# Dealing the peak units of an attention block to its three places in twos

**Profiler page.** One profiled execution on the slowest core, in us unless ns is written; L12 is line 12 of the kernel. 1 busy time (PEld: TensorE's weight loads), 2 busy tenths in 40 slices (PEclk: granted clock), 3 DMA queues, 4 the chain that ended last, 5 costly groups with the idle time before them and its releaser, 6 DMA issues. The chain is left out here.

```text
span 568.0 us, 11075 instructions; the slowest of 8 cores (563.3 to 568.0 us)
## 1 busy us (share of the span) xinstructions
PE 499.3 (88%) x4124; PEld 199.3 (35%) x4124; DVE 453.5 (80%) x1194; ACT 331.3 (58%) x420; POOL 50.6 (9%) x106
## 2 busy tenths in 40 slices
PE   0969997897899999999999999999998998787995
PEld 0545765232323222322222222222223223326774
DVE  3387274986899999999999999999999982517773
ACT  1165533564457676686777677687787878580111
POOL 1720000200010100030000000000000001202220
PEclk9979999577889999999999999999999999998999
DMA  7228841062003400001513000000000003402001
GB/s 202 94 87 209 187 149 37 1 94 59 20 20 58 76 20 20 2 18 32 82 48 104 2 1 1 2 1 3 2 1 2 1 0 96 148 2 76 10 21 48
DMA packets 29160, 28.91 MB, mean 51 GB/s; under 512 B 3505, under 2 KB 28338, under 8 KB 29106
## 3 DMA queue, kind: packets, MB, share of 16 engines
q1 hardware_dynamic: 26626, 24.26, 18.0%
q10 hardware_dynamic: 1840, 1.84, 1.1%
q0 software_dynamic: 640, 2.10, 1.0%
HBM read 16.52 MB, written 11.54 MB: 49 GB/s over the span
## 5 line engine op out<-in xcount | busy, mean ns | idle before, releaser
L1317 ACT ACTIVATE prob<-score 128x1024 f32<-128x1024 f32 (+3 forms) x320 | 271.7, 897 | 124.3 <-PE score L1188 69.2
L1342 DVE TENSOR_REDUCE pmax<-slot 128x1 f32<-128x512 f32 x384 | 239.4, 682 | 7.7 <-PE slot L1153 7.4
L1153 PE MATMUL slot<-kst,qst 64*128 64x512 f16 (+3 forms) x640 | 188.7, 368 | 25.3 <-DVE pmax L1337 7.2
L1181 PE MATMUL score<-qst,kst 64*128 64x512 f16 (+3 forms) x640 | 151.5, 356 | 2.5 <-ACT prob L1317 2.1
L1204 PE MATMUL acc<-prob,val 128*17 128x512 f32 (+3 forms) x1280 | 151.9, 547 | 0.2 <-ACT yraw L1298 0.2
L1153 PEld LDWEIGHTS slot<-kst,qst 64*128 64x128 f16 x640 | 50.4, 95 | 207.3 <-DVE pmax L1342 126.0
L1337 DVE CUSTOM_DVE_ANT_0 sums<-slot,mask_qk 128x256 bf16<-128x256 f32 (+3 forms) x256 | 111.0, 485 | 5.3 <-PE slot L1153 2.8
L1181 PEld LDWEIGHTS score<-qst,kst 64*128 64x128 f16 x640 | 38.2, 95 | 22.9 <-ACT prob L1317 11.5
L1188 PE MATMUL score<-mask_kq,pick 64*128 64x64 f16 x512 | 44.5, 196 | 0.0
L1188 PEld LDWEIGHTS score<-mask_kq,pick 64*128 64x128 f16 x512 | 34.8, 99 | 11.4 <-issue 1.6
L1204 PEld LDWEIGHTS acc<-prob,val 128*17 128x17 f32 x1280 | 21.6, 96 | 36.5 <-issue 31.7
(11 more groups left out here) (158 smaller groups left out, 367.3 us busy)
## 6 DMA issues: line engine op xcount, KB each, us to landing
kst<-k_scratch SPq DMA_DIRECT2D x24, 128.0 KB, 4.4
qst<-q_scratch SPq DMA_DIRECT2D x24, 128.0 KB, 6.3
x_all<-x_in SPq DMA_DIRECT2D x4, 512.0 KB, 10.6
xn_scratch<-xn SPq DMA_DIRECT2D x4, 512.0 KB, 6.3
q_scratch<-part SPq DMA_DIRECT2D x8, 256.0 KB, 3.9
k_scratch<-part SPq DMA_DIRECT2D x8, 256.0 KB, 3.2
y_scratch<-yt POOLq DMA_DIRECT2D x8, 256.0 KB, 2.3
earlier_yraw<-y_scratch SPq DMA_DIRECT2D x4, 512.0 KB, 4.3
```

The costliest lines, as they stand in the source:

```text
L1153: last = nc.tensor.matmul(slot[w % SLOTS][:, at:at + wd], qst[c % BUFS][rows_of(h), column(n, h), P * i:P * (i + 1)], kst[seg][rows_of(h), ...
L1181: last = nc.tensor.matmul(score[half][:, e, 0:wd], keys, qst[c % BUFS][rows_of(h), column(n, h), t0:CH], start=True, stop=not diag)
L1317: nc.scalar.activation(prob[(2 * b + half) % (2 * PROBS)][:, :, 0:wd], score[half][:, :, 0:wd], ACT.Exp, scale=by).then_inc(exp_done, 1)
L1342: last = nc.vector.tensor_reduce(dst, src, AX.X, ALU.max)
```

**Starting point.**

| What | Value |
|---|---|
| measured time, median of 3 | 570.07 us |
| profiled execution, its own time | 569.67 us |
| its span, slowest core | 568.0 us (cores 563.3 to 568.0) |
| mean granted TensorE clock by core | 0.955 to 0.963 |
| PE (matmul) busy | 499.3 us, 88% |
| DVE (VectorE) busy | 453.5 us, 80% |
| ACT (ScalarE) busy | 331.3 us, 58% |

**Reference program.**

```python
xn = _layernorm(x)                                  # (4, 2048, 256)
q, k = split(xn @ W_attn);  v = _heads(xn, 16)
scores = einsum('bhtd,bhsd->bhts', q, k) * scale
attn = softmax(where(causal, scores, NEG_INF))
y = einsum('bhts,bhsd->bhtd', attn, v)
e = v[:, :, 1:, :] - y[:, :, :-1, :]
qa = -leaky_relu(-q[:, :, 1:, :] * scale, 0.02);  ka = sigmoid(0.02 * heads(xn[:, :-1] @ W_k2) * scale)
y2 = einsum('bhts,bhsd->bhtd', tril(einsum('bhtd,bhsd->bhts', qa, ka)), e)
x + merge(y) @ W_proj + merge(y2) @ W_proj + ffn(xn)
```

**Change tried.** One line of the list's maker is changed, the number of units that each of the three places gets. `x` counts the places (0: after the first `scores`, 1: after the second, 2: after `product`).

```diff
         for x in range(3):
             if x < 2:
                 steps.append(("scores", b, x))
             elif b:
                 steps.append(("product", b - 1, 0))
-            share = (len(todo) - before + 2 - x) // (3 - x)
+            share = min(2 * -(-(len(todo) - before) // (2 * (3 - x))), len(todo) - before)
             steps += [("peak", w, 0) for w in todo[before:before + share]]
             before += share
```

**After the run.** The edit cost 2.6% of the run time.

With the change the kernel took 586.6 us, the median of 4 runs (584.66 to 587.94), against 570.41 us before in the same comparison (569.53 to 575.11). The ratio is 1.0265, with a 95% interval of 1.0232 to 1.0298: slower by 2.65%, some 15 us. Each ratio in this text is estimated from the single runs, without executions in which the cores of one die had a lower clock, and so differs by up to 0.4% from the quotient of the medians beside it.

A forecast was written before the change was run, and what follows sets the result against it. The prediction took VectorE to bound the attention from about 160 to 460 us; 75 products times 0.15 to 0.22 us added 11 to 16 us on its path, giving 582 us, with a range of 571 to 590 us.

The forecast's parts named there:

- The direction and the mechanism: Attention, 160 to 460 us: VectorE starves about 0.2 us behind each full-width product; chance 0.80 for slower by over 0.2%.
- The counter-case: At the product: scores right behind it and overlapping paired units shorten TensorE's stretch; about 567 us, chance 0.12 for faster.
- The sum: Full-width products after the first chunk: 75 with three or four units, times 0.15 to 0.22 us, 11 to 16 us.
- Short products: Products of the diagonal blocks, at cell ends: shorter, so they hide the starving of VectorE and add nothing.
- the empty place: The place after the product, left without a unit at three or four units per block; next scores run ahead of the unit.

**Why the prediction was right, and where it was off.**

**The direction and the mechanism were right.** The main cause of the loss is that VectorE, which bounds the attention from about 160 to 460 us, runs dry behind most of the full-width products. With three or four units to deal, the change moves the last unit from behind the product to ahead of it, and the first `scores` step of the next block comes in between. So the stretch from that unit to the next one grew from 1.30 to 1.53 us. VectorE has three maxima of 0.61 us, 1.84 us, to work on, and the next unit needs 0.39 us to be written: 1.69 us fitted, 1.92 us do not. VectorE's idle time in that stage rose from 5.6 to 18.1 us on one core, and that core's span by 12.3 us. In the median of the cores the stage from the first to the last peak unit grew from 366.3 to 379.7 us, while the work of all engines stayed nearly the same.

**The stretch is the cause, and not the order.** Each line is one profiled execution; the stage runs from the first to the last peak unit, as the median (and range) of the eight cores.

| Kernel | stage, us |
|---|---|
| before | 366.3 (363.9 to 367.1) |
| the change: no unit between the product and the next scores | 379.7 (376.1 to 383.0) |
| two units behind the product, none between the second scores and it | 377.8 (375.5 to 381.9) |
| a unit right ahead of the product and two right behind it | 367.5 (366.7 to 368.0) |
| order of before, product longer by 0.22 us | 383.4 (380.7 to 387.6) |
| order of the change, product shorter by 0.21 us | 367.5 (365.7 to 371.2) |

The first four kernels do the same work and differ in the order alone, and the two that leave `scores` and a product together between two units are those that lose: 586.6 us for the change, and 584.91 us (ratio 1.0219, 1.0078 to 1.036) for the other. With a unit on each side of the product it was 572.57 us, ratio 1.003 (0.9991 to 1.0069), no difference that can be told. The last two change the length of the stretch in either order (and TensorE's work with it), and the time follows the length. With the longer product the kernel took 593.3 us against 573.58, though in the order of before. With the shorter one it took 578.79 against 573.58, though in the changed order, which wins back 70% of the 2.65% in the time and, in its profiled execution, all but 1.2 us of 13.4 in the stage.

**ScalarE has no part in it.** With half of its exponentials left out, and the changed order, the time was 584.58 us, although the profile names an exponential as what the scores waited for.

**The counter-case did not come.** The prediction's strongest way to the other side was that scores issued right behind the product and units in pairs shorten TensorE's stretch, to 567 us. Paired units do overlap: in the changed kernel the trace shows two of them within 0.38 us, as long as one takes. But the stretch across the product grew all the same, and VectorE, busy for 98% of the stage before, had only 5.6 us of idle time to win. The prediction put that at 4 to 5 us, a little low.

**The sum was sized a little low.** It took 75 products times 0.15 to 0.22 us, 11 to 16 us, and 582 us as the likeliest time, 12 us more; the measured ratio of 1.0265 on 570.07 us is 15.1 us, the upper end, and the median was 586.6 us. Both factors were off, in opposite directions, so that the sum came out closer than its terms, which is luck in part. The list of steps has 78 full-width products after the first chunk's with three or four units. Of the 90 full-width products that lie between two units on one core between 160 and 460 us, 64 have 1.45 us or more from unit to unit (none of 95 had before), and 51 waits of VectorE stand behind full-width products: not each one leaves it dry. All 55 waits have 0.29 us on average, not 0.2. The usual ones are 0.16 to 0.41 us, and the longest, 1.7 us, fell on a granted clock of 0.54, which the sum did not have.

**Short products hide the empty place, nearly.** The prediction let the short products at the end of a cell cost nothing. In the changed kernel four waits, 1.1 us in all, stand behind products of 256 columns, against one of 0.15 us before. The reason can be read in the kernel with the shorter product, where the same place shows waits of 0.47 us: the unit that had stood behind the 384-column product is gone from there, a 256-column product follows soon, and VectorE gets one unit in 2.42 us. That is some 1 us of the 15.

The Trainium skill, "Perfetto Trace Analysis", section "Identifying Performance Opportunities", advises to look for the gaps of the busiest engine, and says that the same gap repeating can mean too few SBUF or PSUM buffers for the next tile. The trace agrees as far as the gaps go: 55 of them, 0.29 us each, on VectorE, with three banks for the units. The gaps came with the order, though, at three banks before and after; whether a fourth bank would close them was not tried.

**What to carry to other kernels.**

When one in-order engine feeds another through a ring of buffers, compare the longest stretch in which it sends nothing with what the ring holds: here three maxima of 0.61 us, less the time until a bank's free signal is turned into a written one. A reordering that leaves all totals alone can move that stretch by 0.2 us. Here, where the fed engine was busy for 98% of the stage and the stretch recurred 64 times on a core, that made the stage 13.4 us longer. Put a unit directly on each side of the longest step, and deal the rest as convenient: here a pair behind the product in place of one further back cost at most 0.7%.

**What the runs showed of the hardware that was not expected.**

- Two heads of the product take as long as four: 1.04 us for four matmuls of 512 columns against 1.05 us for eight. With the product split in two, a full-width block took about 1 us more of TensorE, and the kernel was 11.5% slower.
- A group of 128 more columns per head behind the product delays the next unit by 1.20 - 0.98 = 0.22 us, and that edit alone cost 3.0% (2.2 to 3.9%) of the kernel's time.
- For a few us a core's granted clock can fall to about half (0.54 from 202 to 205 us), and one such dip made the longest of VectorE's waits, 1.66 us.
- The releaser in the profile can be a bystander: the 0.85 us ahead of the scores' weight load is put down to ScalarE's exponential in one kernel and to "issue" in the other, and is the time in which TensorE worked on the product in both.
